# Half of q's projection in three fp32r passes in units 3 to 7, and effT scaled early by GpSimd

### Which function is being tuned?

```python
def ffn(x):                       # W + lora_B @ lora_A, rows scaled
    eff_W = W + lora_B @ lora_A
    column_norm = sqrt(sum(eff_W * eff_W, axis=1))
    return (x @ W.T + (x @ lora_A.T) @ lora_B.T) / column_norm * magnitude

def attn(h):                      # 32 heads of q, 8 of k and v, D = 128, HID = 512
    q, k, v = h @ Wq, h @ Wk, h @ Wv
    o_lin = gla_scan(softmax(q), softmax(k), v, log_sigmoid(k) / 16)
    y = sliding_window_attn(rope(q), rope(k), v)       # window 64
    o = bfloat16(0.5 * y + 0.5 * o_lin)
    return o @ Wo

x = x + 0.5 * ffn(layernorm(x))
x = x + attn(layernorm(x))
x = x + 0.5 * ffn(layernorm(x))
```

### What was edited?

Parts 2 and 3 of q(3) to q(7) are multiplied as hi x hi, hi x lo and lo x hi, with fp32r operands. ScalarE rounds these parts of Wq at the end of its unit, as soon as the load has come and the q before has been projected; GpSimd subtracts them behind the widening of o. The same split of xT is made once. The scaling of effT and the sum of its parts move from VectorE's units to GpSimd, ahead of and behind the first rope and scaling steps.

```diff
+SPLIT_FROM = 3
+SPLIT_K = KT // 2
...
+        wq_hi = sb("wq_hi", [P, SPLIT_K, QW], F32R)
+        wq_lo = sb("wq_lo", [P, SPLIT_K, QW], F32R)
+        xT_hi = sb("xT_hi", [P, SPLIT_K, P], F32R)
+        xT_lo = sb("xT_lo", [P, SPLIT_K, P], F32R)
...
                 for k in parts:
                     first, last = k == 0, k == KT - 1
-                    mm = pe.matmul(q_bank[:, :], xT[:, k, OWN, :], wq_raw[u % QBUF][:, k, :], start=first, stop=last)
+                    if u < SPLIT_FROM or k < SPLIT_K:
+                        mm = pe.matmul(q_bank[:, :], xT[:, k, OWN, :], wq_raw[u % QBUF][:, k, :], start=first, stop=last)
+                        continue
+                    pe.wait_ge(xT_lo_made, 1)
+                    j = k - SPLIT_K
+                    pe.wait_ge(wq_lo_made, (u - SPLIT_FROM) * SPLIT_K + j + 1)
+                    pe.matmul(q_bank[:, :], xT_hi[:, j, :], wq_hi[:, j, :], start=False, stop=False)
+                    pe.matmul(q_bank[:, :], xT_hi[:, j, :], wq_lo[:, j, :], start=False, stop=False)
+                    mm = pe.matmul(q_bank[:, :], xT_lo[:, j, :], wq_hi[:, j, :], start=False, stop=last)
...
+            def round_wq(g, j):
+                if not SPLIT_FROM <= g < KVH:
+                    return
+                act.wait_ge(wq_in[g % QBUF], 16 * (g // QBUF + 1))
+                act.wait_ge(q_made, g)
+                act.activation(wq_hi[:, j, :], wq_raw[g % QBUF][:, SPLIT_K + j, :], ACT.Copy).then_inc(wq_hi_made, 1)
...
+            act.wait_ge(xT_made[1], 2)
+            act.activation(xT_hi[:, :, :], xT[:, SPLIT_K:KT, OWN, :], ACT.Copy).then_inc(xT_hi_made, 1)
             exp_q(0)
...
                 if not last:
                     soften(u + 1)
+                    round_wq(u + 3, 0)
+                    round_wq(u + 3, 1)
...
             for u in range(UNITS):
                 last = u == UNITS - 1
-                if 1 <= u <= KT:
-
-                    dve.wait_ge(ffn_made, 2)
-                    dve.tensor_tensor(effT[:, u - 1, :], effT[:, u - 1, :], colscale[:, :], ALU.mult)\
-                       .then_inc(eff_scaled, 1)
-                if KT < u < UNITS - 1:
-                    for a in ((1,), (2, 3))[u - KT - 1]:
...
-                        dve.tensor_tensor(colscale[:, :], effT[:, 0, :] if a == 1 else colscale[:, :], effT[:, a, :],
-                                          ALU.add).then_inc(eff_summed, 1)
...
+            def rest_wq(g, j):
+                if not SPLIT_FROM <= g < KVH:
+                    return
+                pool.wait_ge(wq_hi_made, (g - SPLIT_FROM) * SPLIT_K + j + 1)
+                pool.tensor_tensor(wq_lo[:, j, :], wq_raw[g % QBUF][:, SPLIT_K + j, :], wq_hi[:, j, :].bitcast(F32),
+                                   ALU.subtract).then_inc(wq_lo_made, 1)
...
+            def scale_eff():
+                pool.wait_ge(ffn_made, 2)
+                pool.wait_ge(scale_made, 1)
+                pool.wait_ge(xn_made[1], 3)
+                for k in range(KT):
+                    pool.tensor_tensor(effT[:, k, :], effT[:, k, :], colscale[:, :], ALU.mult).then_inc(eff_scaled, 1)
+
+            def sum_eff():
+                pool.wait_ge(eff_scaled, KT)
+                pool.wait_ge(ffn_scaled, 2)
+                for a in range(1, KT):
...
+                    pool.tensor_tensor(colscale[:, :], effT[:, 0, :] if a == 1 else colscale[:, :], effT[:, a, :],
+                                       ALU.add).then_inc(eff_summed, 1)
...
+            scale_eff()
             rope_q(0)
             rope_k(0)
             scale_q(0)
             scale_k(0)
+            sum_eff()
+            pool.wait_ge(xT_hi_made, 1)
+            pool.tensor_tensor(xT_lo[:, :, :], xT[:, SPLIT_K:KT, OWN, :], xT_hi[:, :, :].bitcast(F32), ALU.subtract)\
+                .then_inc(xT_lo_made, 1)
             for u in range(UNITS):
                 last = u == UNITS - 1
                 if not last:
                     rope_q(u + 1)
                 if u >= 1:
                     widen_o(u - 1)
+                    rest_wq(u + 2, 0)
+                    rest_wq(u + 2, 1)
                 split_wo(u, 0)
                 split_wo(u, 1)
```

More of the change, by code:

```diff
@@ L165, in layer_program @@
         wo_hi_made, wo_lo_made = sem("wo_hi_made"), sem("wo_lo_made")
+        wq_hi_made, wq_lo_made = sem("wq_hi_made"), sem("wq_lo_made")
+        xT_hi_made, xT_lo_made = sem("xT_hi_made"), sem("xT_lo_made")
         tables_in, lora_in, mag_in, fw_in = (
@@ L887, in _ @@
                 last = u == UNITS - 1
-                if 1 <= u <= KT:
-                    dve.wait_ge(ffn_made, 2)
-                    dve.tensor_tensor(effT[:, u - 1, :], effT[:, u - 1, :], colscale[:, :], ALU.mult)\
-                       .then_inc(eff_scaled, 1)
-                if KT < u < UNITS - 1:
-                    for a in ((1,), (2, 3))[u - KT - 1]:
-                        dve.wait_ge(eff_scaled, KT)
-                        if a > 1:
-                            dve.wait_ge(eff_summed, a - 1)
-                        dve.tensor_tensor(colscale[:, :], effT[:, 0, :] if a == 1 else colscale[:, :], effT[:, a, :],
-                                          ALU.add).then_inc(eff_summed, 1)
                 copy_kr(u)
@@ L1018, in split_wo @@
                                    ALU.subtract).then_inc(wo_lo_made, 1)
+            def scale_eff():
[8 more added lines that the diff above has]
+                for a in range(1, KT):
+                    if a > 1:
+                        pool.wait_ge(eff_summed, a - 1)
+                    pool.tensor_tensor(colscale[:, :], effT[:, 0, :] if a == 1 else colscale[:, :], effT[:, a, :],
+                                       ALU.add).then_inc(eff_summed, 1)
             def widen_o(u, heads=slice(0, GRP), part=0):
```

### What does the profiler show before the change?

The page is one execution under the profiler, slowest core; times in us unless marked ns, Lnnn a source line. Parts: engine busy times, 40 slices in busy tenths (PEclk is TensorE's granted clock), DMA queues, the critical chain, the costliest instruction groups (busy, mean ns, idle before and its releaser), DMA issues.

```text
span 150.3 us, 2584 instructions; the slowest of 8 cores (149.5 to 150.3 us)
## 1 busy us (share of the span) xinstructions
PE 145.1 (97%) x716; PEld 107.8 (72%) x716; DVE 101.7 (68%) x322; ACT 98.3 (65%) x345; POOL 81.7 (54%) x83
## 2 busy tenths in 40 slices
PE   7999979999999999999999999999999999999992
PEld 7744336668578678957877887689768987776971
DVE  2375776354989598597969927991898497257832
ACT  3165232579966976997696779677967788763130
POOL 3033300363677785877777666665677568576100
PEclk9999999999999999999999999999999999999999
DMA  4999999488970595198079629304300520000002
GB/s 106 225 183 227 295 356 349 198 222 288 282 322 7 198 297 207 35 338 323 9 218 225 259 96 301 161 4 140 144 0 0 185 98 0 0 0 2 4 0 70
DMA packets 4958, 23.96 MB, mean 159 GB/s; under 512 B 560, under 2 KB 816, under 8 KB 2896
## 3 DMA queue, kind: packets, MB, share of 16 engines
q1 hardware_dynamic: 4896, 23.66, 50.5%
q10 hardware_dynamic: 48, 0.13, 0.3%
HBM read 23.53 MB, written 0.26 MB: 158 GB/s over the span
## 4 chain that ended last, share of the span: by engine, by line
PE 91%; DVE 5%; issue 1%; ACT 1%; POOL 0%; DVEq 0%; POOLq 0%
PE bank L342 18%; PE bank L327 17%; PE bank L444 5%; PE bank L483 5%; PE bank L410 5%; PE bank L479 5%; PE bank L363 4%; PE bank L365 4%; PE bank L295 4%; PE bank L469 3%; PE bank L306 3%; PE bank L524 2%; PE bank L283 2%; PE bank L392 2%; PE bank L417 2%; PE bank L459 1%
## 5 line engine op out<-in xcount | busy, mean ns | idle before, releaser
L1017 POOL TENSOR_TENSOR wo_lo<-wo_raw,wo_hi 128x512 fp32r<-128x512 f32 x32 | 40.4, 1276 | 11.8 <-ACT wo_hi L556 11.6
L327 PE MATMUL bank<-wq_raw,xT 128*128 128x512 f32 x64 | 30.2, 596 | 0.2
L342 PE MATMUL bank<-wkv_raw,xT 128*128 128x256 f32 x128 | 30.1, 379 | 0.0
L342 PEld LDWEIGHTS bank<-wkv_raw,xT 128*128 128x128 f32 x128 | 23.5, 190 | 3.2 <-issue 0.5
L556 ACT ACTIVATE wo_hi<-wo_raw 128x512 fp32r<-128x512 f32 x32 | 20.3, 639 | 0.0
L907 DVE CUSTOM_DVE_ANT_0 sc<-bank,cst 128x128 f32<-128x128 f32 x32 | 7.4, 287 | 18.0 <-PE bank L410 18.0
L995 POOL TENSOR_TENSOR rc_q<-rc_q,rs_q 128x512 f32<-128x512 f32 x8 | 12.9, 1607 | 11.6 <-DVE rs_q L825 11.6
L327 PEld LDWEIGHTS bank<-wq_raw,xT 128*128 128x128 f32 x64 | 11.0, 190 | 8.9 <-issue 8.5
L692 ACT ACTIVATE sc<-sc,scmin 128x128 f32<-128x128 f32 x32 | 12.5, 403 | 1.7 <-DVE scmin L907 1.7
L363 PE MATMUL bank<-wo_hi,o_r 128*128 128x512 f32 x28 | 13.5, 483 | 0.0
L604 ACT ACTIVATE es_q<-bank,nmax_q 128x128 f32<-128x128 f32 x32 | 11.3, 370 | 1.3 <-DVE rs_q L825 1.3
(11 more groups left out here) (125 smaller groups left out, 323.3 us busy)
## 6 DMA issues: line engine op xcount, KB each, us to landing
wq_raw<-wq_dram SPq DMA_DIRECT2D x8, 1024.0 KB, 10.3
wo_raw<-wo_dram SPq DMA_DIRECT2D x8, 1024.0 KB, 6.7
wkv_raw<-wkv_dram SPq DMA_DIRECT2D x8, 512.0 KB, 7.8
effT<-fwT_dram SPq DMA_DIRECT2D x4, 256.0 KB, 6.4
cst<-consts_dram SPq DMA_DIRECT2D x1, 512.0 KB, 15.1
x_ident<-x_own_dram SPq DMA_DIRECT2D x1, 320.0 KB, 4.4
x_ident<-x_past_dram SPq DMA_DIRECT2D x1, 256.0 KB, 7.4
mT<-mag_dram SPq DMA_DIRECT2D x1, 256.0 KB, 9.7
```

The costliest lines, as they stand in the source:

```text
L327: mm = pe.matmul(q_bank[:, :], xT[:, k, OWN, :], wq_raw[u % QBUF][:, k, :], start=first, stop=last)
L342: mm = pe.matmul(kv_made_in[:, t, :, :], xT[:, k, t, :], wkv_raw[u % KVBUF][:, k, :], start=k == 0, stop=k == KT - 1)
L1017: pool.tensor_tensor(wo_lo[g % OBUF][:, h, :], wo_raw[g % 2][:, h, :], wo_hi[g % OBUF][:, h, :].bitcast(F32), ALU.subtract).then_inc(wo_lo ...
```

### What were the times without the change?

| What | Value |
|---|---|
| time of the profiled execution | 152.39 us |
| span of its slowest core | 150.3 us |
| spans of the 8 cores | 149.5 to 150.3 us |
| TensorE (PE) matmul busy | 145.1 us, 97% |
| VectorE (DVE) busy | 101.7 us, 68% |
| ScalarE (ACT) busy | 98.3 us, 65% |
| GpSimd (POOL) busy | 81.7 us, 54% |
| chain that ended last, share of PE | 91% |
| PE, q's projection (L327), 64 matmuls | 30.2 us |
| ACT, rounding of Wo (L556), 128x512 | 32 of them, mean 639 ns |
| POOL, rest of Wo (L1017), 128x512 | 32 of them, mean 1276 ns |

### Faster or slower?

Run time went up by 1.0%.

The changed kernel took 154.19 us (median of 6 runs, 152.51 to 154.75) against 152.49 us before (6 runs). The ratio is 1.0102, with a 95% interval of 1.0076 to 1.0128. The forecast was 151.4 us, with a range of 150.5 to 152.6.

A forecast was written before the change was run, and what follows sets the result against it. The prediction took TensorE to bound the kernel, one matmul group following the other through units 1 to 5. It summed 152.45 - 1.6 saved + 0.6 given back = 151.4 us, with a range of 150.5 to 152.6 us.

The forecast's parts named there:

- The saving on TensorE: Parts 2 and 3 of q's projection: six fp32r matmuls, 1.40 us, replace 1.72 us, saving 1.6 us over five halves.
- GpSimd's added work fits: Two subtractions per unit, about 2.5 us, mostly fit GpSimd's idle time, 1.75 us ahead of k's scaling in unit 1.
- effT early hardly shows: effT's early scaling falls into GpSimd's idle time, takes 1.3 us pieces from VectorE and hardly shows on TensorE.
- I give back 0.2 to 0.3 us in two or three units, 0.6 us: ScalarE's roundings wait for Wq at unit ends, delaying gates from 59.68 to near 60.3; cost 0.6 us in all.
- The landing: q(4)'s Wq load, issued at 49.92, needs 9.3 us or more and so lands at about 59.2.
- The slack of 0.4 us: Between ScalarE's copies of o and q's heads and the scores at 62.56, some 0.4 us of the delay is absorbed.
- strongest way to the other side: Late Wq stalls TensorE 0.6 us at the scores in five units, 3.0 against 1.6: 153.9 us; slower given 0.12.

### Why was the prediction wrong?

**The main cause.** The change puts a wait for a load into ScalarE's line of work, ahead of the gates and the copies that TensorE needs. On the slowest core the load of Wq(4) was issued at 49.63 us, behind Wo's, which SyncE held until GpSimd had finished the unit (47.68), and behind Wkv's, which it held until TensorE had projected k and v (49.26); it was there at 60.34. ScalarE there stood idle for 2.70 us, and TensorE then for 2.03 us ahead of the scores of unit 2 (0.74 us on the core with the least). That took back the whole saving of five shorter halves, 1.65 us, on the slowest core. With the loads of Wq(4) to Wq(7) issued ahead of these two, and nothing else changed, the kernel took 150.86 us instead of 154.19; with the wait and the roundings alone put into the kernel before, it took 155.93.

**The saving on TensorE (forecast 0.32 us in each of five halves, 1.6 us): right.** A half took 1.39 us instead of 1.72. With the loads issued early it shows in the time: 150.86 us against 152.39, 1.5 us less by the medians, and 1.7 us by the ratio of 0.9888.

**GpSimd's added work fits: right.** It had 1.21 us left ahead of the scaling of k (1.75 before), and with the early loads all this work costs nothing that shows.

**effT early hardly shows: right.** With only this move made in the kernel before, the ratio was 1.0012 (0.9988 to 1.0035).

**"I give back 0.2 to 0.3 us in two or three units, 0.6 us": this step failed.** The mechanism was named, ScalarE's wait for q(4)'s Wq, but the term was mis-sized: it measured up to 2.03 us, in one unit. Two readings behind it were off.
- The landing was taken at the fastest of four loads in the trace before, 9.3 us. The very load in question, issued at 49.92 us, took 10.4 us in that trace, and 10.71 after the change. That puts the gates at 61.41 us and not near 60.3. With 10.4 us the prediction's own steps give gates near 61.4, 1.7 us late, and with 0.4 us of slack 1.3 us of idle time in this unit alone.
- The slack of 0.4 us was read from the kernel before, while TensorE came to the scores earlier after the change. It had finished its projection of k and v at 61.93 us and not at 62.56, so the same delay of ScalarE hit 0.6 us harder. The load went out only 0.29 us sooner (49.63 against 49.92).

That load in the trace of the kernel before, on the same core:

```profile
L230 SPq DMA_DIRECT2D wq_raw<-wq_dram x1: 767/767/767, 49.9 to 49.9; - x1
...
DMA to landing us min/median/max: 10.4/10.4/10.4
```

The prediction's strongest way to the other side, ScalarE waiting for a late Wq in each of five units and TensorE idle for 0.6 us each time, was spread wrongly as well: it was one idle time of up to 2.03 us in unit 2. That its sum, 153.9 us, lies near the measured 154.19 is luck. At the ends of units 2 and 3 ScalarE's wait for the load was at most 1.33 us on any core, and on the slowest core TensorE had no further idle time ahead of the scores.

**What the prediction did not have at all: the clock.** In its one run at full clock the changed kernel only ties with the one before (152.51 against a median of 152.49 us). The 1.7 us between that and the median come with a lower clock on one to five cores in five of six runs: 12 of 48 readings were at 0.989, with spans of 151.9 to 152.9 us where the others had 148.5 to 150.9. The time is that of the slowest of 8 cores, so one core suffices. How it happens is shown by the kernel before with the roundings and their wait alone: after 1.92 us of idle time ahead of the same scores, one core's granted clock fell from 1.00 to 0.50, the four groups of matmuls behind took 1.66 us more, and the next scores came 1.5 us later than on the other cores. With that idle time of the changed kernel filled by matmuls that nobody reads, 1 reading of 80 was at 0.989, and its fall lay in another place, while the time was still 153.35 us. That the twelve falls of the changed kernel itself lie in unit 2 is inferred from these two runs, as none of its own runs with a fall left a trace.

### What carries over to other kernels?

A wait for a load costs what stands behind it in the list of the engine that waits: put the step that needs the load behind the work that others wait for, or issue its load ahead of transfers that are held for another reason. Take the landing time of that very load, or the slowest that the trace shows, and read the slack of the line after the saving, not before it. Where TensorE is busy throughout, price an idle time at its length and, on some cores, the clock on top, 1.5 us where a trace here shows it: with 0.7 to 2.0 us of idle time 12 of 48 readings had the lower clock, and 3 of 32 with the roundings and their wait alone. The slowest of eight cores sets the time, so one such core is enough.

### What did the runs show of the hardware?

- An idle time of 1.42 or 1.92 us of TensorE was followed by half the clock, 1.2 GHz instead of 2.4, on single cores; another core kept 1.00 after 2.34 us, and these runs don't show what decides it. The Trainium skill's page "TensorE: Matmul & The Clock Gate", section "HAM oscillation — how this bites in real kernels", describes matmuls that start at the lower clock because TensorE had waited for a transfer. The trace with the roundings and their wait alone agrees in the order of events, with 0.50 granted after 1.92 us of idle time that began with the wait for Wq; the waits in the page's example are longer, and here the measurement decides.
- Two fp32 matmuls of 128x512 took 1.72 us, 0.86 us each, and one with fp32r operands 0.23 us. The Trainium skill's page "FP8 and Floating Point Precision", section "TensorE Precision Notes", says that true fp32 goes through the array in four passes; the trace agrees, with a factor of 3.7. Three passes of fp32r therefore save only 0.16 us of 0.86.
- GpSimd's addition for the rope of q became faster through the move of effT. Its group before and after (mean ns of one behind the busy time):

```profile
L995 POOL TENSOR_TENSOR rc_q<-rc_q,rs_q 128x512 f32<-128x512 f32 x8 | 12.9, 1607 | 11.6 <-DVE rs_q L825 11.6
```

```profile
L1018 POOL TENSOR_TENSOR rc_q<-rc_q,rs_q 128x512 f32<-128x512 f32 x8 | 10.2, 1269 | 0.0
```

In the kernel before it ran beside VectorE's scaling of effT (60.95 and 60.21 us in unit 2) and took 1.71 us there. On the slowest core the six additions beside VectorE's scaling or sum of effT took 1.71 to 1.73 us, and one without such a neighbour 1.26 us. With only effT moved and nothing else changed, all eight took 1.27 us in the mean, so VectorE's work beside it made it slower:

```profile
L982 POOL TENSOR_TENSOR rc_q<-rc_q,rs_q 128x512 f32<-128x512 f32 x8 | 10.2, 1269 | 0.0
```
